# Full attention: the order of second scores, weighing and strips within a step

### Which function is being tuned?

```python
def proj(W, b):
    return (x @ W + b).reshape(B, T, NUM_HEADS, HEAD_DIM).transpose(0, 2, 1, 3)
q = _rope(proj(Wq, bq))
k = _rope(proj(Wk, bk))
v = proj(Wv, bv)
scores = jnp.einsum('bhqd,bhkd->bhqk', q, k) / jnp.sqrt(jnp.asarray(HEAD_DIM, dtype=x.dtype))
attn = jax.nn.softmax(scores, axis=-1)
ctx = jnp.einsum('bhqk,bhkd->bhqd', attn, v)
ctx = ctx.transpose(0, 2, 1, 3).reshape(B, T, D_MODEL)
return ctx @ Wo + bo
```

### Which lines change?

Second score 2 moves behind the weighing, next to second score 3, on TensorE. A strip moves from the end of its step to the place between the second maximum unit and the weighing; its place in the ring of three banks, and so ScalarE's order, becomes 0, 1, strip, 2, 3. Values and turned context stay at the end of a step.

```diff
--- before.py
+++ after.py
@@ -981,8 +981,15 @@
                     at[SPREAD_AT + kind * NQC + c].append(("spread", k + 2, kind, c))
         return at
 
+    def strips_of(more):
+        return [unit for unit in more if unit[0] == "spread"]
+
+    def others_of(more):
+        return [unit for unit in more if unit[0] != "spread"]
+
     def line_order(k, last=False):
-        return [[("exp", k, step, i) for i in range(GH)] + more for step, more in enumerate(phase_line(k, last))]
+        return [[("exp", k, step, i) for i in range(2)] + strips_of(more) + [("exp", k, step, i) for i in range(2, GH)] + others_of(more)
+                for step, more in enumerate(phase_line(k, last))]
 
     def flat(units):
         return sum(units, [])
@@ -1210,14 +1217,15 @@
                     for i in range(2):
                         second_scores(ring, line, b, k, step, i)
                     fill(ring, line, b, units[1:2])
-                    second_scores(ring, line, b, k, step, 2)
+                    fill_line(ring, line, b, strips_of(more))
                     if step:
                         weigh(line, b, k, step - 1)
                     elif k:
                         weigh(line, b, k - 1, NSTEP - 1)
-                    second_scores(ring, line, b, k, step, 3)
+                    for i in range(2, GH):
+                        second_scores(ring, line, b, k, step, i)
                     fill(ring, line, b, units[2:])
-                    fill_line(ring, line, b, more)
+                    fill_line(ring, line, b, others_of(more))
 
             def begin(ring, line):
                 pe.wait_ge(spread_ready, ONE + 16)
@@ -1351,6 +1359,8 @@
                     take_all(ring, units)
                     for i in range(GH):
                         u = step * GH + i
+                        if i == 2:
+                            keep(ring, line, b, strips_of(more))
                         if u == 3 and k:
                             keep_sums(ring, b, k - 1, 1)
                         if u == TB * GH + 3:
@@ -1360,7 +1370,7 @@
                         n = line.take(("exp", k, step, i))
                         line.wait_full(act, n)
                         nc.scalar.activation(probT[:, u % NPB, :], line_bank(n), ACT.Exp, scale=HD1 ** -0.5).then_inc(line_free, 1)
-                    keep(ring, line, b, more)
+                    keep(ring, line, b, others_of(more))
 
             def end(ring, line):
                 keep_sums(ring, B - 1, G - 1, 1)
```

### What does the profiler show before the change?

How to read it: one execution, slowest core, us unless ns; L and a number is a source line. 1 busy time by engine, 2 the same in 40 slices (tenths; PEclk the granted TensorE clock), 3 DMA queues, 4 the chain that set the end, 5 groups by cost and what they waited for, 6 DMA issues and landing times. The chain is left out here.

```text
span 2430.9 us, 44702 instructions
## 1 busy us (share of the span) xinstructions
PE 2026.0 (83%) x12912; PEld 1200.7 (49%) x12913; DVE 1524.4 (63%) x3338; ACT 1312.6 (54%) x3127; POOL 578.8 (24%) x624
## 2 busy tenths in 40 slices
PE   4599989998999979999324899999999999995991
PEld 4367666666666766666222333343343334332770
DVE  5577767776777762222353987877777787760331
ACT  1255545555555555555201376777677677774440
POOL 0334334343343411111465003000300210000115
PEclk6799999999999999999656699999999999998996
DMA  8000001000000011111210000000000000001112
GB/s 267 27 17 17 17 18 31 18 16 18 16 30 19 17 37 40 39 39 39 71 43 8 1 1 10 1 2 2 10 1 2 1 10 1 1 1 72 42 45 75
DMA packets 53803, 67.99 MB, mean 28 GB/s; under 512 B 9313, under 2 KB 42977, under 8 KB 52962
## 3 DMA queue, kind: packets, MB, share of 16 engines
q1 hardware_dynamic: 43618, 45.03, 5.8%
q0 software_dynamic: 9984, 20.47, 2.8%
HBM read 41.35 MB, written 24.12 MB: 27 GB/s over the span
## 5 line engine op out<-in xcount | busy, mean ns | idle before, releaser
L1252 DVE TENSOR_REDUCE a_halfmax<-ps 128x2 f32<-128x1024 f32 x512 | 601.4, 1219 | 133.9 <-PE ps L1139 132.1
L1362 ACT ACTIVATE a_probT<-ps 128x512 f32<-128x512 f32 x1024 | 544.4, 602 | 248.2 <-PE ps L1192 247.3
L1192 PE MATMUL ps<-a_qm,a_padded 64*128 64x512 f32 x1024 | 362.5, 445 | 28.6 <-ACT a_padded L1315 18.0
L1192 PEld LDWEIGHTS ps<-a_qm,a_padded 64*128 64x128 f32 x1024 | 160.1, 186 | 328.8 <-ACT a_probT L1362 276.0
L1139 PE MATMUL ps<-a_padded,a_qs 64*128 64x512 f32 x1024 | 284.3, 475 | 44.4 <-DVE a_halfmax L1252 24.5
L357 PE MATMUL ps<-a_xnb,a_w_qk 128*128 128x512 f32 x512 | 255.8, 625 | 36.0 <-DMA a_w_qk<-in_qkv 19.8
L1202 PE MATMUL ps<-a_probT,a_vaug 128*32 128x512 f32 x2048 | 275.0, 609 | 0.7 <-ACT a_probT L1362 0.7
L535 ACT ACTIVATE a_prob<-a_masked,a_negmax 128x256 f32<-128x256 f32 (+1 forms) x512 | 247.1, 485 | 14.6 <-DVE a_negmax L467 14.6
L316 POOL TENSOR_TENSOR a_qk<-a_rope 128x512 f32<-128x512 f32 x128 | 163.3, 1288 | 359.5 <-DVE a_rope L450 358.6
L805 POOL DMA_DIRECT2D rows_out<-e_y x120 | 64.7, 539 | 654.1 <-DVE e_y L890 314.9
L544 ACT COPY a_probT<-ps 128x512 f32<-128x512 f32 x112 | 65.6, 586 | 253.3 <-PE ps L390 253.3
(11 more groups left out here) (186 smaller groups left out, 3316.3 us busy)
## 6 DMA issues: line engine op xcount, KB each, us to landing
a_w_qk<-in_qkv SPq DMA_DIRECT2D x16, 512.0 KB, 3.6
e_xt<-rows_in SPq DMA_DIRECT2D x120, 64.0 KB, 1.8
rows_out<-e_y POOLq DMA_DIRECT2D x120, 64.0 KB, 1.8
rows_in<-n_zeros SPq DMA_DIRECT2D x1, 4864.0 KB, 29.2
up<-in_up SPq DMA_DIRECT2D x2, 2048.0 KB, 14.5
down<-in_down SPq DMA_DIRECT2D x2, 2048.0 KB, 7.3
rows_in<-n_zeros SPq DMA_DIRECT2D x1, 2816.0 KB, 38.6
x<-in_x SPq DMA_DIRECT2D x8, 256.0 KB, 5.3
```

The lines of the kernel that those rows point to most:

```text
L1192: nc.tensor.matmul(line_bank(n), padded[rows, k % G, HEADS[i] % 2, kt * P:(kt + 1) * P], qm[rows, k % 2, qc * CH:(qc + 1) * CH], start=Tru ...
L1252: nc.vector.tensor_reduce(halfmax[:, k % 2, t, pair::2, c], banks, AX.X, ALU.max, negate=True).then_inc(dve_free, 1)
L1362: nc.scalar.activation(probT[:, u % NPB, :], line_bank(n), ACT.Exp, scale=HD1 ** -0.5).then_inc(line_free, 1)
```

### What were the times without the change?

| what | us |
|---|---|
| median of 3 runs (2429.10 to 2432.05) | 2430.23 |
| profiled execution: its own time | 2432.61 |
| profiled execution: its span | 2430.9 |
| TensorE busy, share of the span | 2026.0, 83% |
| VectorE busy | 1524.4, 63% |
| ScalarE busy | 1312.6, 54% |
| 1700 to 1900 us, inside full attention: TensorE, VectorE, ScalarE busy of 200 us | 186.34, 154.27, 143.55 |
| a query strip on TensorE, from its start to the start of the unit behind it | 0.66 (1782.75 to 1783.41) |
| ScalarE's copy of a query strip; its two copies of a key strip | 0.69; 1.45 |

### What did the forecast say?

In full attention a ring of waits between TensorE and ScalarE, not one engine, was taken to set the pace. Ordinary steps 24 + copies 14 - strips 17 - other steps 2 = +19 us, so 2449 us, range 2420 to 2475.

### Did it help?

Run time went up by 0.60%.

The changed kernel takes 2445.16 us (median of 4 runs, 2442.68 to 2448.42), the kernel before 2431.03 us in the same comparison (2429.10 to 2432.05). The ratio is 1.0060, 95% interval 1.0042 to 1.0077: slower by 14 us, or 10 to 19 us by the interval.

The account below looks back on a forecast made before the run.

Parts of the forecast that it names:

- The 0.43 us that score 2 alone took ahead of the weighing: Ordinary attention step: moving score 2 takes its 0.43 us out of the ring of waits between TensorE and ScalarE.
- the ring: Full attention: waits between TensorE and ScalarE set the 2.60 us step; 2.7 us after, with exponentials 2 and 3 between weighings.
- Ordinary steps: Ordinary steps of full attention: each loses 0.1 to 0.2 us, about nine in each of 16 phases, taken as 24 us.
- Copies of the sums: ScalarE's 0.59 us copies, hidden before, now lie between exponentials 2 and 3: 32 copies, up to 19 us, taken as 14.
- Strips: Steps with strips: key strips save 0.6 us each in 28, 17 us in all; query strips come out about even.
- with the strip ahead of the weighing, copies run beside it: Key strip steps: moving the strip lets its copies run beside the weighing, so 4.12 us becomes about 3.5.
- 3.5 us for a key strip's step: Key strip step after the change: TensorE's ring of about 2.8 us plus 0.66 gives 3.5, against 4.12 before.
- Steps with other work on TensorE: Steps with other extra TensorE work: scores 2 and 3 standing together gain a little, taken as 2 us.
- The way to the other side: Second ring not binding, ordinary steps within 0.05 us of before, copies costing half, strips gaining 0.8 each: near 2420 us.
- the ring through score 1: Ordinary step's second ring: exponential 2 frees score 1's bank; score 1 and second maximum unit precede the weighing; about 2.8 us.

### Why was the prediction right, and where a step of it was wrong?

The prediction said 2449 us, slower with a chance of 0.70; the kernel took 2445.2 us, 14 us above the kernel before. The main cause is what it named: with score 2 behind the weighing, an ordinary step of full attention takes 2.84 us instead of 2.60, because three PSUM banks turn between TensorE and ScalarE. Score 1 needs the bank that exponential 2 frees, score 1 and a maximum unit precede the weighing, and the weighing precedes score 2, which feeds exponential 2. The trace's loop is 0.99 from the weighing to score 2, 0.54 to exponential 2, 0.52 for it, 0.12 to score 1 and 0.66 to the next weighing, 2.83 us in all. With only that maximum unit put ahead of score 1 and so out of the loop, and the same work on every engine, the 94 ordinary steps fell from a mean of 2.84 to 2.69 us and attention by 6.2 us. In the last phase, which has no maximum units, the changed kernel's step is 2.73 us.

The 0.43 us that score 2 alone took ahead of the weighing did leave the ring, as forecast; exponential 2 or 3 and the units ahead of the weighing came in for it. The Trainium skill, page "Perfetto Trace Analysis", section "Optimization Strategy", says that the same gap repeating over a stretch can mean too few buffers in SBUF or PSUM for the next tile. The trace agrees: 0.22 us of TensorE idle in every ordinary step, ended by an exponential that frees one of three banks. No run here had a fourth bank for the ring, so its worth is not shown.

Term by term, from the intervals between weighings in the profiles:

- **Ordinary steps, forecast +24 us: measured +19.6.** The loss for each was 0.21 us on average (forecast 0.1 to 0.2), and 94 intervals were free of all other work, where the forecast counted 144.
- **Copies of the sums, forecast +14 us: about 8 to 10.** The mechanism was right: ScalarE's 0.59 us copy between exponentials 2 and 3 lies on the ring, and an interval with nothing but it takes 3.15 to 3.31 us where it took 2.69 to 2.76. With the copy put ahead of exponential 2 in the changed kernel, and nothing else, attention took 9.8 us less in the profile, and the kernel about 8 less by the ratios (2435.56 us, ratio 1.0026, 1.0014 to 1.0037).
- **Strips, forecast -17 us: the sum came out by luck, and the step behind it was wrong.** The last phase that has strips and the one behind it, which has none, differ by 3.80 us before, over the five intervals that a strip or its copies can touch, and by 2.55 in the changed kernel; 1.25 us less in 14 phases is 17.5 us. But the step "with the strip ahead of the weighing, copies run beside it" took the strips' move for the source of the gain. With score 2 moved and the strips left at the end of the step, they cost only 1.45 us of a phase: 33 us less in 14 phases. The gain is there without the strips' move, because score 2, which had waited for the copies of a key strip (1.45 us) with the weighing behind it, 4.12 us to the step, now stands behind the weighing. Moving the strips as well gave 15 us of that back, because 0.67 us of strip matmuls on TensorE now lengthen the ring just ahead of the weighing, where at the end of the step they ran while score 1 waited for ScalarE. The forecast had this 0.67 us in its 3.5 us for a key strip's step, and 3.50 us is what that step took; what it missed is that without the move the step takes 3.33. The first key strip, moreover, now falls into the interval with the transposes of the sums: 4.03 us, against 3.37 with the strips at the end.
- **Steps with other work on TensorE, forecast -2 us: about -7.** A step with the transposes of the sums fell from 3.60 to 3.38 us.

These terms do not add up to the 15 us by which attention grew, since the strips' 17.5 us are counted against a phase that grew itself: its five intervals without strips went from 14.36 to 15.38 us by the ordinary loss and the copy, less what the sums gained; that is 14 us in 14 phases. Counted by intervals alone, those with strips gave -4.3 us, the ordinary ones +19.6, those with only the copy +6.0, the turning of the maxima +0.8 and the others -7.1.

So the whole is not the sum of its halves. Score 2 moved alone: 2428.96 us, ratio 1.0008 (0.9993 to 1.0023), no difference, since 21 us lost in ordinary steps and 6 in copies were won back in the intervals with strips and in steps with other work. Strips moved alone: 2420.57 us, ratio 0.9962 (0.9946 to 0.9978), faster by 9 us by that ratio. Both: 1.0060, slower by 14. Alone, the strips' move takes the copies out from ahead of score 2 and earns 12 us in the strips' intervals; together with score 2's move, that wait is already gone, and only the cost is left. The forecast gave each half a gain or a loss of its own. Its total held because the larger gain of one half and the loss of the other, 33 and 15 us, happen to differ by about the 17 it had written for the strips.

The way to the other side that it named, the ring through score 1 not binding and ordinary steps within 0.05 us of before, did not occur: they lost 0.21 us each.

### What carries over to other kernels?

Where each engine has slack and the step still does not shrink, write down each loop of waits that closes over one step, through the buffer ring as well as through the data, and sum its durations; a reorder takes an item out of one loop and puts another in. Put side work (strips, copies of sums) where its engine is waiting in the longest loop, not merely early: once score 2 had moved, the same two matmuls cost 13 us more of attention ahead of the weighing than behind the scores. And run the halves of a change apart, since each may be free or good where both together are not.

### What did the runs show of the hardware?

The two second scores that use different halves of the array's rows overlap. In the changed kernel scores 2 and 3 together take 0.50 us in the profile (from 1772.74), as long as one alone (0.49, at 1773.92), and the next maximum unit starts 0.34 us behind them, at 1773.08. The Trainium skill, page "TensorEngine Tiling (Array Packing)", section "Key Properties", says that different tiles of the array can load weights and multiply in parallel; the trace agrees, with those 0.50 us for two. This overlap did not shorten the ordinary step, since TensorE's work was not what set it.

What stands behind a lone score matters too. From score 2 to the weighing, which uses all 128 rows, the kernel before needed 0.43 us (1778.20 to 1778.63); from a maximum unit (two matmuls) to the lone score behind it, both of 64 rows, the changed kernel needs 0.23 us (1773.08 to 1773.31). No run here separates the reason.
